# A four-layer graph network: first edge layer on 64 rows per pair, sorting stage and far one-hots in 16 bits

**Profile.** One profiled execution on the slowest core, in us unless ns is written; L12 is line 12 of the kernel. 1 busy time (PEld: TensorE's weight loads), 2 busy tenths in 40 slices (PEclk: granted clock), 3 DMA queues, 4 the chain that ended last, 5 costly groups with the idle time before them and its releaser, 6 DMA issues. The chain is left out here.

```text
span 21980.4 us, 385868 instructions
## 1 busy us (share of the span) xinstructions
PE 13601.8 (62%) x124067; PEld 11455.4 (52%) x124067; DVE 10104.3 (46%) x18587; ACT 5835.1 (27%) x11169; POOL 9659.4 (44%) x10017
## 2 busy tenths in 40 slices
PE   0344444555556666666677677767777776777465
PEld 0222222555446656565566566656656665666464
DVE  7544445443881121212455555555555555555413
ACT  0000000111453333333333333333333333333233
POOL 0355554666244434343344444444444444444342
PEclk9666665555667777777888788878888887888677
DMA  2111111111364434344233233323322332333343
GB/s 77 34 39 39 40 39 37 51 52 51 142 225 114 116 107 114 108 115 109 76 82 83 60 82 81 80 62 82 82 68 77 80 82 61 81 83 80 83 113 91
DMA packets 1281245, 1800.95 MB, mean 82 GB/s; under 512 B 558054, under 2 KB 817510, under 8 KB 1279974
## 3 DMA queue, kind: packets, MB, share of 16 engines
q1 hardware_dynamic: 978113, 1423.30, 21.8%
q0 software_dynamic: 296960, 327.11, 7.6%
q10 hardware_dynamic: 5040, 35.13, 0.4%
HBM read 1475.83 MB, written 308.76 MB: 81 GB/s over the span
## 5 line engine op out<-in xcount | busy, mean ns | idle before, releaser
L1141 POOL DMA_INDIRECT rows_buf<-feature_table,idx_buf x4320 | 4343.4, 1005 | 5145.2 <-DMA idx_buf<-src_idx 3448.4
L866 POOL DMA_INDIRECT rows_buf<-feature_parts,idx_buf x2176 | 2053.1, 944 | 2889.6 <-PE banks L921 1926.2
L908 PE MATMUL banks<-sums_space,tmp 128*128 128x192 bf16 x13720 | 2116.6, 280 | 1590.4 <-issue 1051.6
L1221 PE MATMUL banks<-table_parts,tmp 128*128 128x64 bf16 x36750 | 1643.7, 202 | 1509.6 <-issue 1351.2
L878 ACT ACTIVATE sums_space<-banks 128x384 bf16<-128x384 f32 x3920 | 1635.1, 452 | 3320.3 <-PE banks L895 2342.3
L908 PEld LDWEIGHTS banks<-sums_space,tmp 128*128 128x128 fp8e4 x13720 | 1478.8, 138 | 1837.8 <-issue 1815.7
L1221 PEld LDWEIGHTS banks<-table_parts,tmp 128*128 128x128 fp8e4 x36750 | 1417.3, 104 | 1704.6 <-issue 1697.6
L895 PE MATMUL banks<-table_parts,tmp 128*128 128x192 bf16 x13720 | 2097.4, 277 | 298.6 <-DMA tmp<-one_hots 281.0
L716 POOL DMA_INDIRECT rows_buf<-attention_table,idx_buf x1664 | 1570.5, 944 | 1452.1 <-DVE parts L1442 899.8
L1197 PE MATMUL banks<-attr_buf,params 128*128 128x256 f32 x5660 | 1950.9, 465 | 333.5 <-issue 166.3
L1209 PEld LDWEIGHTS banks<-params,hidden 128*128 128x128 f32 x11320 | 1781.5, 219 | 578.4 <-issue 411.9
(11 more groups left out here) (385 smaller groups left out, 21556.5 us busy)
## 6 DMA issues: line engine op xcount, KB each, us to landing
tmp<-one_hots SPq DMA_DIRECT2D x1855, 448.0 KB
attr_buf<-cell_attr SPq DMA_DIRECT2D x875, 128.0 KB
one_hots<-tmp SPq DMA_DIRECT2D x245, 448.0 KB
attr_buf<-attr SPq DMA_DIRECT2D x680, 128.0 KB
rows_buf<-feature_table,idx_buf POOLq DMA_INDIRECT x4320
gathered_rows<-rows_buf SPq DMA_DIRECT2D x208, 272.0 KB
rows_buf<-gathered_rows SPq DMA_DIRECT2D x208, 272.0 KB
rows_buf<-feature_parts,idx_buf POOLq DMA_INDIRECT x2176
```

The lines of the kernel that those rows point to most:

```text
L866: pool.indirect_dma_start(out=far_rows[:, u, t, :], out_offset=None, in_=table3, in_offset=bass.IndirectOffsetOnAxis(ap=idx_buf[:, u, t:t ...
L908: ins = pe.matmul(bank[4 + h][:, half * 3 * D:(half + 1) * 3 * D], dst_cells[:, k, :, j, half], cell_rows[:, q, j % 2 * 3 * D:(j % 2 + 1) ...
L1141: pool.indirect_dma_start(out=edge_rows[:, u, t, :], out_offset=None, in_=table, in_offset=bass.IndirectOffsetOnAxis(ap=idx_buf[:, u, t:t ...
L1221: ins = pe.matmul(expanded[:, j * D:(j + 1) * D], src_cells[:, w.k, j, side * P:(side + 1) * P], table_parts[:, 2 * (w.k * CELLS + j) + si ...
```

**Starting point.**

- time, median of three runs: 21,937.61 us (21,903.69 to 21,982.82)
- the profiled execution, its time and its span: 21,982.09 and 21,980.4 us
- busy over the whole span: TensorE, weight loads, VectorE, ScalarE, GpSimd: 62%, 52%, 46%, 27%, 44%
- 0 to 250 us: VectorE busy, DMA share: 106.66 us, 0.50
- 250 to 500 us: VectorE busy, DMA share: 245.77 us, 0.00
- 13,000 to 15,000 us, within the edge layers: TensorE, VectorE, ScalarE busy: 1444.33, 1060.36, 633.17 us
- granted TensorE clock in that stretch: 0.83

**Computes.**

```python
for l in range(5):
    h = leaky(x @ W1[l] + b1[l]) @ W2[l] + b2[l]
    e = leaky(edge_attr @ We1[l] + be1[l]) @ We2[l] + be2[l]   # edge_attr: 212500 x 32, e: 212500 x 64
    msg = h[src] * e * dot_scale[l]
    agg = segment_sum(msg, dst, num_segments=12500)
    x = layer_norm(x + agg * res_w[l]) * ln_g[l] + ln_b[l]
```

**Patch.** The first edge layer's two matmuls contract 64 rows each, rows 0 to 63 for the first pair of tiles and rows 64 to 127 for the second, where both contracted all 128 rows with a weight block that is zero in the other half. They write two banks, half of each, and these two banks serve every work, where each parity of works had a bank of its own; so the first layer of a work waits for the copy of the work just before it. The far one-hot is made from bf16 place numbers in SBUF and bf16 keys, with the tile index innermost, where it read f32 from a bank and from SBUF. In the sorting stage the cell comparison, the scan, the product and their reductions have bf16 operands, and the index loads are issued so that the blank records are stored only after they have landed.

```diff
-        group_key = rows_space[...].bitcast(F32)
+        group_key = rows_space[:, 2 * U * G * D:2 * U * G * D + L.cell_far * G]
+        place_numbers = rows_space[...].rearrange("p (e g) -> p e g", g=G)
...
-        group_hot = not_hot
+        group_hot = onehot[:, 0, :, :]....bitcast(BF16).rearrange("p (s e g) -> p s e g", s=2, g=G)
...
-        in_cell = [acc_flat[...].rearrange("p (c t) -> p c t", c=NC) for n in range(2)]
-        running = [acc_flat[...].rearrange("p (c t) -> p c t", c=NC) for n in range(2)]
+        halves = acc_flat[:, 0:2 * RC].bitcast(BF16)
+        in_cell = [halves[...].rearrange("p (c t) -> p c t", c=NC) for n in range(2)]
+        running = [halves[...].rearrange("p (c t) -> p c t", c=NC) for n in range(2)]
...   (ranks, keep, cell_number and cell_of in bf16 likewise)
+                sp.dma_start(strip_edges, ...).then_inc(s_idx[2], 16)      # moved from last to first
                 sp.dma_start(src_near..., ...).then_inc(s_idx[0], 16)
...
             def _(act):
+                act.wait_ge(s_idx[2], 16)
+                act.wait_ge(s_idx[0], 16)
+                act.wait_ge(s_idx[1], 32)
                 act.wait_ge(s_blank, 1)
                 for s in range(NS):
                     act.dma_start(records[...], blank...)
...
                     then(dve.tensor_tensor(
-                        in_cell[s % 2][:, :, 1:W + 1], cell_f[:, s * W:(s + 1) * W].unsqueeze(1).broadcast_to([P, NC, W]),
-                        cell_number.unsqueeze(2).broadcast_to([P, NC, W]), ALU.is_equal))
+                        in_cell[s % 2][:, :, 1:W + 1], cell_number,
+                        cell_of[:, s * W:(s + 1) * W].unsqueeze(1).broadcast_to([P, NC, W]), ALU.is_equal))
...
-            def hidden_bank(w):
-                return bank[4 + w.side]
+            hidden_banks = banks[:, 4:6, 0:2 * P]
...
+                pool.iota(place_numbers, pattern=[[1, P], [0, G]], base=1, ...).then_inc(s_pool, 1)
...
-                    act.activation(hidden[:, w.side, :], hidden_bank(w), ACT.Identity, bias=b1).then_inc(s_act_hid, 1)
+                    act.activation(hidden[:, w.side, :].rearrange("p (n e) -> p n e", n=2), hidden_banks, ACT.Identity, bias=b1).then_inc(s_act_hid, 1)
...
                     if not early:
-                        pe.wait_ge(s_act_hid, w.n - 1)
+                        pe.wait_ge(s_act_hid, w.n)
                     for pair in range(2):
-                        ins = pe.matmul(hidden_bank(w)[:, pair * 2 * P:(pair + 1) * 2 * P], w1[:, pair * P:(pair + 1) * P],
-                                        attr_buf[:, w.attr, :, :].rearrange("p a e -> p (a e)"), start=True, stop=True)
+                        half = slice(pair * (P // 2), (pair + 1) * (P // 2))
+                        ins = pe.matmul(hidden_banks[:, pair, :], w1[half, pair * P:(pair + 1) * P],
+                                        attr_buf[half, w.attr, :, :].rearrange("p a e -> p (a e)"), start=True, stop=True)
                     ins.then_inc(s_hid, 1)
...
-                            ins = pe.matmul(far_bank[:, 0:3 * D], group_hot[:, w.slot, t, :], sent[:, w.side, t, :],
+                            ins = pe.matmul(far_bank[:, 0:3 * D], group_hot[:, w.slot, :, t], sent[:, w.side, t, :],
...
                     dve.tensor_tensor(
-                        group_hot[:, w.slot, :, :], bank[7][:, 0:P].unsqueeze(1).broadcast_to([P, G, P]),
-                        group_key[:, bass.ds(w.g * G, G)].unsqueeze(2).broadcast_to([P, G, P]), ALU.is_equal).then_inc(s_hot, 1)
+                        group_hot[:, w.slot, :, :], place_numbers,
+                        group_key[:, bass.ds(w.g * G, G)].unsqueeze(1).broadcast_to([P, P, G]), ALU.is_equal).then_inc(s_hot, 1)
```

More of the change, by code:

```diff
@@ L225, in build @@
         edge_rows = rows_space[:, 0:2 * U * G * D].bitcast(F32).rearrange("p (u g d) -> p u g d", u=U, g=G)
-        group_key = rows_space[:, 2 * U * G * D:2 * U * G * D + 2 * L.cell_far * G].bitcast(F32)
+        group_key = rows_space[:, 2 * U * G * D:2 * U * G * D + L.cell_far * G]
+        place_numbers = rows_space[:, 2 * U * G * D + L.cell_far * G:2 * U * G * D + L.cell_far * G + P * G].rearrange("p (e g) -> p e g", g=G)
         products_flat = onehot[:, 1, :, :].rearrange("p g e -> p (g e)")
@@ L251, in build @@
         pick = sb("pick", [3 * G * H, G * H], BF16)
-        group_hot = not_hot
+        group_hot = onehot[:, 0, :, :].rearrange("p g e -> p (g e)").bitcast(BF16).rearrange("p (s e g) -> p s e g", s=2, g=G)
         ones_bf = parts[:, :, :, :].rearrange("p s n a -> p (s n a)")[:, 0:P]
@@ L479, in build @@
         NC = CHUNKS * CELLS
-        cell_number = small[:, at:at + NC]
         most = small[:, at + NC:at + 2 * NC]
@@ L488, in build @@
         RC = NC * (W + 1)
-        in_cell = [acc_flat[:, n * RC:(n + 1) * RC].rearrange("p (c t) -> p c t", c=NC) for n in range(2)]
-        running = [acc_flat[:, (2 + n) * RC:(3 + n) * RC].rearrange("p (c t) -> p c t", c=NC) for n in range(2)]
+        halves = acc_flat[:, 0:2 * RC].bitcast(BF16)
+        in_cell = [halves[:, n * RC:(n + 1) * RC].rearrange("p (c t) -> p c t", c=NC) for n in range(2)]
+        running = [halves[:, (2 + n) * RC:(3 + n) * RC].rearrange("p (c t) -> p c t", c=NC) for n in range(2)]
         strip_edges = acc_flat[0:NS, 0:SPAN].bitcast(I32)
         strip_edges_f = stage_flat[0:NS, 0:SPAN]
[L493 to L496, removed]
+        ranks = [stage_flat[:, n * NC * W // 2:(n + 1) * NC * W // 2].bitcast(BF16).rearrange("p (c t) -> p c t", c=NC) for n in range(2)]
+        at = NC * W
+        cell_number = stage_flat[:, at:at + NC * W // 2].bitcast(BF16).rearrange("p (c t) -> p c t", c=NC)
+        at += NC * W // 2
+        keep = stage_flat[:, at:at + (RC + 1) // 2].bitcast(BF16)[:, 0:RC].rearrange("p (c t) -> p c t", c=NC)
+        at += (RC + 1) // 2
+        cell_of = stage_flat[:, at:at + NEAR // 2].bitcast(BF16)
+        at += NEAR // 2
         cell_f = stage_flat[:, at:at + NEAR]
@@ L502, in _ @@
             def _(sp):
+                sp.dma_start(strip_edges, dst_groups[0:L.near_groups, :].rearrange("(s g) e -> s (g e)", s=NS)).then_inc(s_idx[2], 16)
                 sp.dma_start(src_near.rearrange("p (g t) -> p g t", t=G),
@@ L506, in _ @@
                 sp.dma_start(next_near[P - 1:P, :], dst_tiles[0:1, 1:NEAR + 1]).then_inc(s_idx[1], 16)
-                sp.dma_start(strip_edges, dst_groups[0:L.near_groups, :].rearrange("(s g) e -> s (g e)", s=NS)).then_inc(s_idx[2], 16)
                 sp.wait_ge(s_hot_t, 1)
@@ L530, in _ @@
                                    pattern=[[1, P]], channel_multiplier=-1).then_inc(s_pool, 1)
-                pool.iota(cell_number, pattern=[[1, NC]], base=0, channel_multiplier=0,
+                pool.wait_ge(s_hot_t, 1)
+                pool.iota(cell_number, pattern=[[1, NC], [0, W]], base=0, channel_multiplier=0,
                           allow_small_or_imprecise_dtypes=True).then_inc(s_pool, 1)
@@ L579, in _ @@
                 then(dve.scalar_tensor_tensor(out=cell_f, in0=is_own, scalar=-64.0, in1=cell_f, op0=ALU.mult, op1=ALU.add))
+                then(dve.tensor_copy(cell_of, cell_f))
                 dve.wait_ge(s_attr[0], 32)
@@ L784, in open_slice @@
             own_tiles = bass.ds(first * G, far * G)
-            d.add(dve.tensor_copy(bank[iota_bank][:, 0:P], iota1[:, :]))
+            if iota_bank is not None:
+                d.add(dve.tensor_copy(bank[iota_bank][:, 0:P], iota1[:, :]))
             d.add(dve.tensor_scalar(tiles, block_of[:, own_tiles], window[:, :], gathered_near[:, :], ALU.is_equal, ALU.max))
@@ L1134, in _ @@
             def _(pool):
+                pool.iota(place_numbers, pattern=[[1, P], [0, G]], base=1, channel_multiplier=0,
+                          allow_small_or_imprecise_dtypes=True).then_inc(s_pool, 1)
                 with pool.Fori(0, HF // U) as i:
@@ L1249, in turn @@
                     if w_ahead:
-                        hidden_layer(w_ahead, early and w_ahead.n < 2)
+                        hidden_layer(w_ahead, early and w_ahead.n < 1)
                     if w_later:
@@ L1270, in _ @@
                 dve.sem_inc(s_strip, 1)
-                first, d = open_slice(dve, 7, HF, group_key, products_flat[:, 0:HF * G])
+                first, d = open_slice(dve, None, HF, group_key, products_flat[:, 0:HF * G])
                 dve.wait_ge(s_dve, d.count)
+                dve.wait_ge(s_pool, 1)
                 def leaky(w):
```

**Outcome.** New time over old: 1.0331, so slower.

The changed kernel takes 22,667.98 us against 21,945.91 us: a ratio of 1.0331, 95% interval [1.0318, 1.0345]. It is slower by 722 us.

What follows compares the result with a forecast made beforehand. In the edge-layer passes TensorE was taken to hold the pace for near works, VectorE for far ones. 350 + 110 - 110 + 63 + 70 = 483 us off 21,938 gave about 21,450 us, range 20,950 to 21,850 us.

Steps and rivals of the forecast that it cites:

- the charge of 110 us for the shared banks: Edge layers: first layer waits 1.5 us for the previous copy; expansion hides it for near works, 540 far pay 0.2 us each.
- The first layer on 64 rows: Edge layers: overlapping row halves cost about half, some 900 us less TensorE; about 40%, 350 us, shows as gain.
- The one-hots in 16 bits: Far works: one-hot takes 0.6 us less of VectorE's 1.21 us, 325 us in all; a third, 110 us, shows.
- The sorting stage and the loads: Sorting stage: comparison and product halve, saving 63 us, scan unchanged; index loads ahead of blank stores remove perhaps 70 us.
- The strongest way to the other side: Edge layers: halves do not overlap, far works wait 1.5 us, 810 us against 243 us gains: about 22,500 us; slower 0.10.

**Why the prediction was wrong.**

It forecast 21,450 us, a gain of 2.2%; the kernel became 3.3% slower, 22,668 us, outside the range.

**The main cause is the wait that comes with the shared pair of hidden banks.** Before, even and odd works had a bank each, and the first layer of a work waited for ScalarE's copy of the work two before. Now one pair of banks serves all, and it waits for the copy of the work just before. TensorE stood 1236.7 us for that copy, against 8.0 us. That longer wait alone, one constant in the kernel before, made it 4.0% slower (23,431 us against 22,526 us on one chip); with the first layer put back as it was, and the rest of the change kept, the kernel was 1.3% faster than before (ratio 0.9874).

**The step that failed: the charge of 110 us for the shared banks.** The prediction saw the conflict, and read 1.5 us of delay off the trace. Then it took near works to be covered by the row expansion, and charged the 540 far ones 0.2 us each, without giving a reason for so little. The first half of that holds. Sorted by what TensorE did just before, the waits behind an expansion come to 67.8 us (204 waits, 870 first layers); those behind the sums, with no expansion between, come to 1164.6 us (510 waits, 530 first layers). That is 2.3 us a wait, where 0.2 us was charged. By the ratio of the kernel with the wait alone, the term is 4.0% of 21,946 us, some 870 us, and not 110 us.

The wait is that long because it closes two circles. TensorE's next first layer needs ScalarE's copy; the copy stands in ScalarE's order behind the high part, which makes the first of the product's three bf16 parts. The high part waits for VectorE's multiply, and that for TensorE's second layer. It also waits for TensorE's sums, which read the buffer that it writes. This second circle is the one that grew: over the whole run TensorE's sums ended 1715 us of ScalarE's idle time ahead of the high part, against 505 us before, while VectorE ended 1631 us of it, against 1935 us. Before, these circles had a work more to go round. Moving the copy ahead of the high part on ScalarE brought the ratio from 1.0331 to 1.0045 and the wait from 1236.7 to 371.1 us: most of the length came from what the copy stood behind, not from the copy.

**The first layer on 64 rows: 350 us expected, nothing shown.** The two halves do overlap, but the first layer went from 1.05 to 0.70 us, not to half. With the wait in place 128 rows ran just as long (ratios 1.0325 and 1.0331), though TensorE's wait for the copy was 1142.5 us with them, on a slower chip, and 1236.7 us with 64 rows: part of what is saved ahead of a wait for ScalarE comes back in the wait. Without the wait, with four hidden banks, two for each parity of works, 64 rows gained 0.33%, some 75 us with an interval of 50 us either way. TensorE's busy time a work was the same there, 5.30 and 5.28 us: the granted clock was 0.78 with 64 rows and 0.82 with 128, and the unchanged second layer took 1.40 us a work against 1.32 us.

**The one-hots in 16 bits: 110 us expected, about right without the wait, open with it.** The operation fell from 1.21 to 0.68 us, 540 x 0.533 = 288 us of VectorE. With the first layer put back the kernel gained 1.26%, 277 us of 21,946; 145 us of that are the sorting stage, which leaves about 130 us, with an interval of some 50 us either way. Under the wait less of it shows. The changed kernel with 128 rows and the kernel before with the wait added have ratios of 1.0325 and 1.0396, 156 us of 21,946 apart. The sorting stage makes up 144 us of that on their chip, which leaves 12 us, with an interval of some 60 us either way. Their two profiled executions differ by 103 us in the hybrid passes, so how much is left is not settled.

**The sorting stage and the loads: 133 us expected, about 145 us measured.** Comparison and product fell from 1793 and 1792 ns to 978 and 1000 ns, 35 x 1.61 = 56 us for 63 expected. The scan stayed at 3.53 us, as forecast, and the reductions, which the forecast left out, did not move either (2.77 us for the longer one). The Trainium skill, "VectorE: DVE Perf Modes", section "The perf-mode tier table", gives the elementwise operation of two tensors double speed in bf16 and the reduction none; these lines agree. The loads ahead of the blank stores gave more than the 70 us expected: VectorE's waits for them fell from 119.2 us to 9.5 + 16.2 us, and the loop over the strips started at 94.2 us in place of 185.4 us.

So the sum that holds is 4.0% of 21,946 us for the wait, 869 us with an interval of some 40 us, less 145 us for the sorting stage: 724 us. Measured were 722 us, closer than that interval could promise. Under that wait the other two terms leave nothing that the runs show clear of noise.

**The strongest way to the other side**, named in the prediction, had 22,500 us: every far work waiting the full 1.5 us, 810 us in all. It was close in its size, and wrong in its condition, that the row halves not overlap. They did, and it made no difference; so the chance of 0.10 for a slower kernel was put too low.

What stays open: why the granted clock is lower with the 64-row form. The runs show that it goes with the form (0.78 to 0.80 in the three kernels with it, 0.82 or 0.83 in the five without, and 0.78 against 0.82 on one chip), and not by what.

**What to carry to other kernels.**

Giving up a double buffer to make an instruction shorter can put the consumer's whole turn into the producer's loop, as it did here: follow the circle from the write, through every engine, to the copy that frees the buffer, and see what stands ahead of that copy in its engine's order, before pricing what is saved. A buffer that an instruction on the way writes is part of the circle, and not only its inputs. If a copy frees a buffer for the engine that sets the pace, let it go ahead of work that waits for that engine. When a loss can be read off the trace (1.5 us a far work, 810 us in all), do not charge a seventh of it without a reason that can be named.

**What the runs showed of the hardware that was not expected.**

- The first layer of a work, two f32 matmuls of 256 columns that make four records, took 0.70 us with 64 rows each, side by side, against 1.05 us with 128 rows: a factor of 1.5. The Trainium skill, "TensorEngine Tiling (Array Packing)", section "Theoretical Speedup", has up to 2; the trace shows less in this form.
- The granted clock fell with the 64-row form: 0.78 against 0.82 on one chip, two kernels of each form, and the same between the two kernels with four hidden banks that differ in nothing but the rows, on two chips. These are means between the two levels of 1.2 and 2.4 GHz (0.5 and 1.0). Between the last two, the unchanged second layer went from 308 to 322 ns a record.
- With the tile index innermost, the one-hots that serve as weights lie 16 bytes apart from column to column, and their load took 145 ns in the median, against 98 ns when they lay side by side.
